# A rotation loop rebuilt from products of 128x128 matrices to products of 32x32 blocks

**Profiler page.** The page is one execution under the profiler, slowest core; times in us unless marked ns, Lnnn a source line. Parts: engine busy times, 40 slices in busy tenths (PEclk is TensorE's granted clock), DMA queues, the critical chain, the costliest instruction groups (busy, mean ns, idle before and its releaser), DMA issues. The chain is left out here.

```text
span 2503.2 us, 42482 instructions
## 1 busy us (share of the span) xinstructions
PE 2032.3 (81%) x13740; PEld 1343.2 (54%) x13740; DVE 1521.6 (61%) x3741; ACT 1129.9 (45%) x2930; POOL 882.0 (35%) x997
## 2 busy tenths in 40 slices
PE   2767888764588888888888699999995049999997
PEld 0222333321488888888887355555553026666665
DVE  5898888851688888888888355555554003444443
ACT  1645666673355555555555255555552012222221
POOL 1111111100677777777777000000000732333221
PEclk9889999988799999999999899999997569999998
DMA  2000000002300000000000111121110242222220
GB/s 84 23 21 25 27 28 28 26 31 111 130 0 0 0 0 0 0 0 0 0 0 0 42 50 50 52 58 56 52 42 25 77 149 72 78 85 85 73 69 7
DMA packets 69316, 103.87 MB, mean 41 GB/s; under 512 B 15560, under 2 KB 58253, under 8 KB 68439
## 3 DMA queue, kind: packets, MB, share of 16 engines
q1 hardware_dynamic: 48531, 71.97, 8.7%
q0 software_dynamic: 20672, 30.38, 4.3%
HBM read 57.48 MB, written 49.98 MB: 43 GB/s over the span
## 5 line engine op out<-in xcount | busy, mean ns | idle before, releaser
L957 ACT ACTIVATE st_F<-st_ps_s 125x512 f32<-125x512 f32 x400 | 206.6, 604 | 126.1 <-PE st_ps_s L895 126.1
L1248 ACT ACTIVATE at_F<-at_ps_s 128x500 f32<-128x500 f32 x400 | 202.7, 599 | 129.2 <-PE at_ps_s L1124 129.2
L301 ACT ACTIVATE PQ<-pq 128x256 f32<-128x256 f32 x552 | 202.2, 366 | 109.6 <-PE pq L239 46.6
L1618 PE MATMUL ex_y<-ex_w,ex_hT 128*128 128x256 f32 (+1 forms) x1024 | 227.5, 380 | 0.0
L243 PE MATMUL pss<-ST,PQ 128*128 128x128 f32 x1104 | 217.2, 284 | 0.0
L1608 PE MATMUL ex_h<-ex_XT,ex_w 128*128 128x465 f32 (+1 forms) x512 | 211.1, 573 | 1.7 <-DMA ex_w<-in_w 1.7
L1618 PEld LDWEIGHTS ex_y<-ex_w,ex_hT 128*128 128x128 f32 (+1 forms) x1024 | 187.4, 185 | 32.5 <-issue 3.2
L1694 DVE TENSOR_TENSOR ex_yo<-ex_y,ex_b 128x256 f32<-128x256 f32 x64 | 27.2, 424 | 265.2 <-PE ex_y L1618 264.3
L303 ACT ACTIVATE ST<-pss 128x128 f32<-128x128 f32 x644 | 177.4, 276 | 13.8 <-PE pss L243 7.8
L1090 POOL TENSOR_TENSOR at_xs<-at_xs,aw_bp 125x512 f32<-125x512 f32 x25 | 31.9, 1277 | 430.3 <-DMA at_xs<-in_x 430.3
L237 PE MATMUL pq<-PQ 128*128 128x128 f32 x920 | 177.7, 275 | 0.0
(11 more groups left out here) (352 smaller groups left out, 4950.4 us busy)
## 6 DMA issues: line engine op xcount, KB each, us to landing
ex_w<-in_w SPq DMA_DIRECT2D x16, 1024.0 KB, 9.6
write_rows<-st_big SPq DMA_DIRECT2D x1, 7812.5 KB
ex_xr<-expert_rows SPq DMA_DIRECT2D x8, 903.0 KB
st_xs<-in_x POOLq DMA_DIRECT2D x50, 125.0 KB, 2.4
xT_tiles<-st_XK POOLq DMA_DIRECT2D x50, 125.0 KB, 2.4
at_xT<-xT_tiles SPq DMA_DIRECT2D x25, 250.0 KB
at_xs<-in_x SPq DMA_DIRECT2D x25, 250.0 KB
x_rows<-x SPq DMA_DIRECT2D x25, 250.0 KB
```

The source lines that it names most:

```text
L301: a.activation(PQ[x][(k + 1) % 2][:, 0:w, :].rearrange("p a b -> p (a b)"), pq[x][:, 0:w * P], ACT.Copy).then_inc(s_p[x], 1)
L957: a.activation(F[g][h][0:T, :], S[h][0:T, :], ACT.Square).then_inc(a_sq, 1)
L1248: a.activation(F[n % 2][h][:, :, :].rearrange("p g t -> p (g t)"), S[h][:, 0:2 * TW], ACT.Square).then_inc(a_sq, 1)
L1618: last = pe.matmul(p_y[n % 2][0:m, 0:C], hT[:, f, j * P:j * P + m], w2s[:, b, f, :], start=(f == 0), stop=(f == FC - 1))
```

**Timings so far.**

- time, median of 3 runs: 2505.92 us (2505.61 to 2509.63)
- the profiled execution: its time, its span: 2504.91 us, 2503.2 us
- PE, DVE, ACT, POOL busy over the span: 81%, 61%, 45%, 35%
- turns of the loop (copies of WT, L316): 46, the first at 669.9 us, the last at 1372.3 us
- 780 to 1000 us, inside the loop: PE, DVE, ACT, POOL busy: 193.63, 176.71, 125.36, 172.61 of 220.00 us
- the same stretch: granted TensorE clock: 1.00

**Task.**

```python
def _build_mat(rots, idx_i, idx_j, ndim):
    def step(mat, t):
        i, j, theta = t
        c = jnp.cos(theta)
        s = jnp.sin(theta)
        ri = mat[i]
        rj = mat[j]
        mat = mat.at[i].set(c * ri - s * rj)
        mat = mat.at[j].set(s * ri + c * rj)
        return (mat, None)
    mat0 = jnp.eye(ndim, dtype=rots.dtype)
    mat, _ = jax.lax.scan(step, mat0, (idx_i, idx_j, rots))
    return mat.T
...
x = x + _L0_gnn_ref(xn, edge_weight, src, dst) + _L0_mix_ref(...)[0]
```

**Change tried.** The inverse is no longer made by seven levels of 128x128 products. `begun` and `level` do five steps on the four diagonal 32x32 blocks, each by itself, and for the inverse and its transpose; `joined` then joins the blocks into 64x64 and these into 128x128. The number of turns of the loop is rounded up to an even one, and two turns stand in the body. The parameters and N have two buffers each; zx is made from the decoded parameters directly, by a transpose of a broadcast column, so the copies of parameters and the diagonals on GpSimd are gone. The one-hot matrix FT of GpSimd is replaced by `own`, made on VectorE, and the copy N + I is gone. VectorE's order in a turn becomes: search of block 0, update of M, decoding, search of block 1, update of M, indices.

```diff
-        self.MOST = SEG * self.W // (2 * (P - 1)) + 1
+        self.MOST = SEG * self.W // (4 * (P - 1)) + 1
...
+        def turns(eng, body):
+            cnt = eng.value_load(nrun[0:1, 0:1], min_val=1, max_val=wr.MOST)
+            with eng.Fori(0, cnt) as j:
+                for b in range(2):
+                    body(j * 2 + b, b)
+            return cnt * 2
...
+                def body(i, b):
+                    fetched(i + 2)
                     g.wait_ge(s_setup, i * 2 + 2); g.sem_inc(s_go, 1)
                     g.wait_ge(s_wts, i + 1); g.sem_inc(s_go, 1)
                     for x in X2:
+                        g.tensor_scalar(r2[:, :], rowk[:, :], nxt[b][:, x, 1:2], nxt[b][:, x, 3:4], ALU.is_equal, ALU.mult).then_inc(s_gc, 1)
+                        g.wait_ge(s_own, i * 2 + (x + 1)); g.sem_inc(s_go, 1)
+                        g.tensor_scalar(r1[:, :], own[b][x][:, :], nxt[b][:, x, 4:5], None, ALU.mult).then_inc(s_gc, 1)
+                        g.wait_ge(s_gc, i * 4 + (2 * x + 2)); g.sem_inc(s_go, 1)
                         g.tensor_tensor(RR[x][:, :], r1[:, :], r2[:, :], ALU.add).then_inc(s_R, 1)
+                        g.wait_ge(s_R, i * 2 + (x + 2)); g.sem_inc(s_go, 1)
+                turns(g, body)
...
+                def put(out, lhsT, rhs, start=True):
+                    return pe.matmul(out, lhsT, rhs, start=start, stop=True, skip_group_check=True)
+                def zrow(i, b, zx_done=None, vs_done=None):
+                    pe.wait_ge(s_par, i + 1)
+                    if zx_done is not None:
+                        pe.wait_ge(s_zx, zx_done)
+                        pe.wait_ge(s_vs, vs_done)
+                    for x in X2:
+                        last = pe.transpose(pv[:, D + x * P:D + (x + 1) * P], par[b][:, x, Z:Z + 1].to_broadcast([P, P]), ident[:, :])
+                    last.then_inc(s_zr, 1)
+                def n_turned(x, i, b, kept_before=None):
+                    pe.wait_ge(s_setup, i * 2 + (x + 1))
+                    if kept_before is not None:
+                        pe.wait_ge(s_ak[x], kept_before)
+                    pe.transpose(pc[x][:, CNT:CNT + P], NN[b][x][:, :], ident[:, :]).then_inc(s_pe[x], 1)
+                def begun(x, i, b):
+                    n, nt, out, acc = NN[b][x], NT[x], pc[x], pa[x]
+                    pe.wait_ge(s_ak[x], i * STEPS + 1)
+                    pe.sem_inc(s_pgo, 1)
+                    for k in range(4):
+                        r = blk(k)
+                        put(out[r, 0:Q], nt[r, r], n[r, r])
+                        put(out[r, Q:2 * Q], n[r, r], nt[r, r])
+                        put(acc[r, 0:2 * Q], ident[r, r], eye2[r, :, :].rearrange("p o q -> p (o q)"))
+                        put(acc[r, 0:Q], ident[r, r], nt[r, r], start=False)
+                        last = put(acc[r, Q:2 * Q], ident[r, r], n[r, r], start=False)
+                    last.then_inc(s_pe[x], 1)
+                def level(x, i, k):
+                    q, out, acc = CQ[x], pc[x], pa[x]
+                    pe.wait_ge(s_ak[x], i * STEPS + (k + 1))
+                    pe.sem_inc(s_pgo, 1)
+                    for m in range(4):
+                        r = blk(m)
+                        if k < 4:
+                            put(out[r, 0:Q], q[r, 1, :], q[r, 0, :])
+                            put(out[r, Q:2 * Q], q[r, 0, :], q[r, 1, :])
+                            put(acc[r, 0:Q], q[r, 0, :], q[r, 2, :], start=False)
+                            last = put(acc[r, Q:2 * Q], q[r, 1, :], q[r, 3, :], start=False)
+                            continue
+                        u = slice(CUT + m * Q, CUT + (m + 1) * Q)
+                        put(out[r, u], ident[r, r], q[r, 2, :])
+                        last = put(out[r, u], q[r, 0, :], q[r, 2, :], start=False)
+                        if m < 3:
+                            t = slice(CUT + P + (m % 2) * Q, CUT + P + (m % 2 + 1) * Q)
+                            put(out[r, t], ident[r, r], q[r, 3, :])
+                            last = put(out[r, t], q[r, 1, :], q[r, 3, :], start=False)
+                    last.then_inc(s_pe[x], 1)
+                def joined(x, i, b, k):
+                    n, nt, u, out = NN[b][x], NT[x], UT[x], pc[x]
+                    t0 = P
+                    pe.wait_ge(s_ak[x], i * STEPS + (k + 1))
+                    pe.sem_inc(s_pgo, 1)
+                    if k == 5:
+                        for m in (0, 2):
+                            put(out[blk(m), CXY:CXY + Q], n[blk(m + 1), blk(m)], u[blk(m + 1), blk(m + 1)])
+                        last = put(out[blk(1), CXY:CXY + Q], nt[blk(0), blk(1)], u[blk(0), t0:t0 + Q])
+                    elif k == 6:
+                        for m in (0, 2):
+                            put(out[blk(m), CUT + (m + 1) * Q:CUT + (m + 2) * Q], u[blk(m), t0:t0 + Q], XY[x][blk(m), 0:Q])
+                        last = put(out[blk(1), CUT + P:CUT + P + Q], u[blk(1), blk(1)], XY[x][blk(1), 0:Q])
+                    elif k == 7:
+                        last = put(out[0:HALF, CXY:CXY + HALF], n[HALF:P, 0:HALF], u[HALF:P, HALF:P])
+                    else:
+                        last = put(out[0:HALF, CUT + HALF:CUT + P], u[0:HALF, t0:t0 + HALF], XY[x][0:HALF, :])
+                    last.then_inc(s_pe[x], 1)
+                def chain_v(x, i, b):
+                    pe.wait_ge(s_m, i * 2 + (x + 1))
+                    pe.wait_ge(s_wts, i + 1)
+                    pe.matmul(pv[:, 0:D], WT[:, x, 0, :], M[:, 0, :], start=True, stop=False)
+                    pe.matmul(pv[:, 0:D], WT[:, x, 1, :], M[:, 1, :], start=False, stop=True).then_inc(s_v, 1)
+                def chain_d(x, i, b):
+                    pe.wait_ge(s_vs, i * 2 + (x + 2))
+                    for r in range(2):
+                        last = pe.matmul(pd[r][:, 0:D + 1], own[1 - b][x][:, r * P:(r + 1) * P], V[1 - b][x][:, :], start=True, stop=True)
+                    last.then_inc(s_dl, 1)
+                pe.wait_ge(s_c, 11)
+                pe.wait_ge(s_eye, 1)
                 for x in X2:
+                    pe.matmul(pc[x], WT[:, 0, 0, :], WT[:, :, :, :].rearrange("p a b c -> p (a b c)"), start=True, stop=True)
+                zrow(0, 0)
                 for x in X2:
+                    n_turned(x, 0, 0)
+                def body(i, b):
+                    for x in X2:
+                        begun(x, i, b)
+                    zrow(i + 1, 1 - b, i + 1, i * 2 + 1)
+                    chain_v(0, i, b)
+                    for k in (1, 2):
                         for x in X2:
+                            level(x, i, k)
+                    chain_d(0, i, b)
+                    for k in (3, 4):
+                        for x in X2:
+                            level(x, i, k)
                     for x in X2:
+                        joined(x, i, b, 5)
+                    pe.wait_ge(s_zx, i + 2)
+                    chain_v(1, i, b)
+                    for k in (6, 7):
+                        for x in X2:
+                            joined(x, i, b, k)
+                    chain_d(1, i, b)
                     for x in X2:
+                        joined(x, i, b, 8)
+                    for x in X2:
+                        n_turned(x, i + 1, 1 - b, (i + 1) * STEPS)
+                    for x in X2:
+                        pe.wait_ge(s_R, i * 2 + (x + 2))
                         for r in range(2):
+                            last = pe.matmul(pw[:, x * D + r * P:x * D + (r + 1) * P], RR[x][:, r * P:(r + 1) * P], UT[x][:, 0:P], start=True, stop=True)
                     last.then_inc(s_wt, 1)
+                done = turns(pe, body)
...
+                def v_kept(x, i, b):
+                    a.wait_ge(s_v, i * 2 + (x + 1))
+                    a.activation(V[1 - b][x][:, 0:D], pv[:, 0:D], ACT.Copy, scale=V[1 - b][x][:, D:D + 1]).then_inc(s_vs, 1)
...
+                def kept(x, i, k):
+                    a.wait_ge(s_pe[x], i * STEPS + (k + 1))
+                    p = pc[x]
+                    if k == 0:
+                        out, src = NT[x][:, :], p[:, CNT:CNT + P]
+                    elif k < 5:
+                        out, src = CQ[x][:, :, :].rearrange("p (o f) q -> p o (f q)", o=2), pca[x][:, :, 0:2 * Q]
+                    elif k in (5, 7):
+                        out, src = UT[x][:, :], p[:, CUT:CUT + P + HALF]
+                    elif k == 6:
+                        out, src = XY[x][:, 0:Q], p[:, CXY:CXY + Q]
+                    elif k == 8:
+                        out, src = XY[x][0:HALF, :], p[0:HALF, CXY:CXY + HALF]
+                    else:
+                        out, src = UT[x][0:HALF, HALF:P], p[0:HALF, CUT + HALF:CUT + P]
+                    a.activation(out, src, ACT.Copy).then_inc(s_ak[x], 1)
...
-                        last = v.scalar_tensor_tensor(q3[:, k, :], zrow, parn[:, x, q:q + 1], zrow, ALU.is_lt, ALU.mult)
```

(183 more changed lines are left out.)

123 lines of the change are left out of this document (15 added, 108 removed).

**Predicted.** It took a ring of waits holding nearly full TensorE and VectorE to bound the 46-turn loop; a likeliest turn of 13.5 us saves 2.1 us each, about 98 us, giving 2408 us, between 2330 and 2510 us.

**Effect.** The edit cost 11.3% of the run time.

The changed kernel takes 2790.14 us (2782.98 to 2796.9, 4 runs) against 2506.78 us: 1.1128 times as long, 95% interval 1.1098 to 1.1158. The profiled execution took 2789.44 us, with a span of 2787.7 us.

The account below looks back on a forecast made before the run.

Parts of the forecast that it names:

- The sum: TensorE's loop turn: about 180 small products 5.0 to 9.7 us, the rest 5.5, joining steps 2, together 12.5 to 17 us.
- 28 to 54 ns: Time of one 32-column product on TensorE in the new inverse, 5.0 to 9.7 us a turn for about 180.
- TensorE's turn at 12.5 to 17 us: TensorE's need in one turn of the loop: small products, the remaining work and the joining steps.
- the likeliest turn of 13.5 us: Loop turn with VectorE and TensorE both nearly full, 2.1 us less than before, about 98 us over 46 turns.
- the 28 ns: Pace read in the earlier stage, where 16 such products, 32 instructions, passed in 0.45 us.
- both waits: In a loop turn, TensorE's 1.78 us for GpSimd's diagonals and VectorE's 2.46 us for zx, both to leave the ring.
- that ring: Loop's chain of waits: GpSimd's copy and diagonals, TensorE's zx, ScalarE's copy, then VectorE's search; holds TensorE and VectorE together.
- the 2.1 us that were forecast: Saving in each of the loop's 46 turns at the likeliest turn of 13.5 us, about 98 us in all.
- VectorE at about 13 us: VectorE's work in a loop turn: 13.2 us before, less two copies of N + I, plus two one-hot matrices.
- GpSimd not the limit: GpSimd loses work in the loop and does not bound the turn; no size given.
- The way to the other side: Products in one block at 70 ns or more: TensorE's turn 20 us, about 2710 us; chance of slower 0.17.

**Why the prediction was wrong.**

The forecast was 2408 us, between 2330 and 2510 us, faster with a chance of 0.80. Measured were 2790 us.

- **Main cause.** The new inverse issues four or five 32x32 products in a row into the same diagonal block. They follow each other slowly, and TensorE's clock falls to half for much of the loop: it was 1.00 there before and 0.67 in the changed kernel. With nothing changed but the order, so that neighbours lie in different blocks, the kernel took 2528.81 us instead of 2790.14 us: 261 of the 283 us lost. At full clock the pace of the first step went from 53 to 20 ns a product, and the clock in the loop rose to 0.88. Why the slow order lowers the clock is not shown.

- **The step that failed: every duration was taken at the full clock that the loop had before.** The sum has no term for the clock, and gives no reason for that. In the changed kernel 21 of 45 turns took 25.2 to 25.7 us at a clock of 0.50 or 0.51, with 60 ns a product in a level and 87 ns in the first step, and the mean turn took 21.65 us. Most of the loss is this. A turn at full clock throughout would take about 16.3 us, by an estimate from two stretches that ran at it: 12.72 us of a turn of the changed kernel, and 3.58 us for the rest of a turn in the variant with unused products that follows here (5.68 us in the changed kernel, nearly all at half clock). So some 5.3 of the 6.0 us lost a turn hang on the clock. That the clock is a cost of its own was tried: a variant with one 128x128 product in place of four of the small ones took 2719.68 us, and five unused 128x128 products a turn, put into it, raised its clock from about 0.68 to 0.94 and made it 54 us faster (2665.58 us). In the changed kernel itself, with the same five products, the turns at a clock of 1.00 took 18.57 us, 3.1 us less than its mean turn, in spite of the added work; that kernel as a whole took 2906.09 us, with instructions fetched during the loop.

- **"28 to 54 ns" a small product, with TensorE's turn at 12.5 to 17 us,** held at full clock: 38 ns in a level, 53 ns in the first step, and the estimate of 16.3 us for a turn. But the likeliest turn of 13.5 us stood near the bottom of that range without a reason, since the 28 ns were read where neighbouring products often lie in different columns, and the prediction said that here they would not. And the forecast's upper end of 2510 us is a turn of 15.7 us, though a turn of 17 us, which the sum allowed, gives some 2570 us. So even with the clock at 1.00 the kernel would have been slower than before, by some 30 us (an estimate, 46 turns of 16.3 instead of 15.61 us). The turn that was hoped for lay in the other order: there the turns at a clock of 0.95 or more took 13.9 to 14.8 us.

- **The page on the order.** The Trainium skill, in "TensorE: Matmul & The Clock Gate", Part 3 (Packing small matmuls), says that a weight load overlaps products in flight only where it goes to other rows of the array, and that products in different 32x32 tiles run side by side. The traces agree: 20 ns against 53 ns for the same 20 products. What holds products of one block back was not tried by a run. The trace of the changed kernel speaks against the sum in PSUM: an instruction that starts a new sum in other columns comes 0.03 us after the one before in its block, like one that adds to a sum. Two instructions with 64 columns took 0.11 us, about twice as long as two with 32, which points to the passing of the columns.

- **"Making zx from parameters decoded a turn ahead takes both waits off that ring."** Half right. (zx is the row in which VectorE searches.) TensorE's wait for GpSimd's diagonals went. VectorE's wait for zx stayed: with the old 128x128 inverse in the new frame it was 2.06 us a turn against 2.46 us before, since ScalarE copies zx behind V, which waits for WT and for TensorE's first level. That kernel took 2492.48 us, some 15 us under the kernel before, with TensorE busy 14.3 of the 15.25 us of a turn, against 13.8 of 15.61 us before (the sum I + N had become products of TensorE). TensorE bounds that loop, so the new frame without the blocks was worth 0.36 us a turn and not the 2.1 us that were forecast for frame and blocks together.

- **VectorE at about 13 us and GpSimd not the limit** was about right, and did not matter. In the changed kernel VectorE was busy 533 of the 974 us between the first and the last copy of WT, 11.8 us of a turn of 21.65 us.

- **The way to the other side, slow products at 70 ns or more and 2710 us,** came nearest, and had a chance of 0.17. Its direction was right, and so was that products of one block follow each other slowly. Its pace was reached only in the first step at half clock (87 ns; a level took 60 ns), and the half clock was not part of it; that its time came near is in part luck.

**What to carry to other kernels.**

When a product of 128x128 is cut into small blocks, price the new products by a row in which neighbours hit the same block, or issue them in turn over the blocks: here the order alone was worth 261 us. Price them also at the lower clock: here TensorE, 95% busy by its records, ran at a mean clock of 0.67, and in a variant of the kernel five unused dense products a turn paid for themselves. Count first what the old limit leaves: here, with the old inverse in the new frame, TensorE's work filled 94% of the turn.

**What the runs showed of the hardware.**

- The same 32x32 float32 products took 53 ns each in the first step when neighbours lay in one block, and 20 ns when they went through four blocks in turn, both at full clock. In one block an instruction with 32 columns followed the one before after 0.03 us, whether it started a sum or added to one.
- The granted clock fell to half in some turns, and to 0.69 in the mean, in a loop in which TensorE's records show it busy 190 of 200 us, and was 1.00 in one with 188 of 200 us. In a variant of the first, five unused products a turn of 128x128 weights and 256 columns took it from 0.68 to 0.94. The Trainium skill ("TensorE: Matmul & The Clock Gate", Part 1) says that activity releases the throttle; the busy time of the records did not tell the two cases apart here.
- Ten more float32 products in the body of a loop of two turns brought 70 packets (1.15 MB) of instructions into a stretch of the loop that had none, with TensorE standing still for 4.4 us at the end of a body and the clock at half after it.
